# GpSimd's merge and bias additions in pieces of 256 columns instead of one operation of 1024

## The edit

Each of the three operations on 128 x 1024 elements becomes four on 128 x 256, one for each tile. The semaphore is raised by the last of the four, so what others wait for comes after the whole group as before; the waits are the same.

```diff
 def merge(n):
     e.wait_ge(s_dvYB, U * (G0 + n + 1) + OFF)
-    v, w = (X[:, bass.ds(U * n, U), :], Y[:, bass.ds(U * n, U), :])
-    e.tensor_scalar(flat(w), flat(w), 0.5, None, ALU.mult).then_inc(s_mdvY, 1)
+    for u in range(U):
+        w = tile(Y, U * n + u)
+        i = e.tensor_scalar(w, w, 0.5, None, ALU.mult)
+    i.then_inc(s_mdvY, 1)
     e.wait_ge(s_mdvY, 2 * GRP * (pas // DEPTH) + 2 * n + 1 + OFF)
-    e.tensor_tensor(flat(v), flat(v), flat(w), ALU.add).then_inc(s_mdvY, 1)
+    for u in range(U):
+        v, w = tile(X, U * n + u), tile(Y, U * n + u)
+        i = e.tensor_tensor(v, v, w, ALU.add)
+    i.then_inc(s_mdvY, 1)
 
 def bias_added(n):
     e.wait_ge(s_dvXN, U * (G0 + n + 1) + OFF)
     e.wait_ge(s_prepB, cnt['B'] + 2 + OFF)
-    x = X[:, bass.ds(U * n, U), :]
-    e.tensor_tensor(x, x, brow[:, :].unsqueeze(1).to_broadcast([P, U, D]), ALU.add).then_inc(s_plXB, 1)
+    for u in range(U):
+        x = tile(X, U * n + u)
+        i = e.tensor_tensor(x, x, brow[:, :], ALU.add)
+    i.then_inc(s_plXB, 1)
```

## The program it belongs to

```python
x = x + 0.5 * L0_ffn(layernorm(x))     # two layers: local attention and a gated feed-forward
x = x + L0_attn(layernorm(x))          # linear attention
x = x + 0.5 * L0_ffn(layernorm(x))     # the same two layers again
x = x + 0.5 * L1_ffn(x)                # ternary weights: relu(x W1 + b1) W2 + b2
x = x + L1_attn(x)                     # gated linear attention
x = x + 0.5 * L1_ffn(x)
```

## Baseline

| | |
|---|---|
| time, median of 3 runs | 3018.66 us (3017.36 to 3021.92) |
| the profiled execution | 3016.43 us, span 3014.5 us |
| TensorE (PE) busy | 2908.0 us, 96% |
| VectorE (DVE) busy | 2364.8 us, 78% |
| ScalarE (ACT) busy | 1744.5 us, 58% |
| GpSimd (POOL) busy | 1701.1 us, 56% |
| L2956, halving of Y, 128x1024 | x16, 46.1 us, mean 2884 ns |
| L2958, sum into X, 128x1024 | x16, 39.8 us, mean 2485 ns |
| L2964, bias into X, 128x1024 | x16, 39.1 us, mean 2444 ns |
| L2218, VectorE's subtraction for gT_lo from gT_full | x64, shortest 691, median 693, longest 2767 ns |
| L2264, VectorE's subtraction for hid_lo | x128, shortest 656, median 693, longest 2854 ns |

### Its profile

The page is one execution under the profiler, slowest core; times in us unless marked ns, Lnnn a source line. Parts: engine busy times, 40 slices in busy tenths (PEclk is TensorE's granted clock), DMA queues, the critical chain, the costliest instruction groups (busy, mean ns, idle before and its releaser), DMA issues.

```text
span 3014.5 us, 95364 instructions
## 1 busy us (share of the span) xinstructions
PE 2908.0 (96%) x34226; PEld 2542.4 (84%) x34226; DVE 2364.8 (78%) x6545; ACT 1744.5 (58%) x4600; POOL 1701.1 (56%) x1852
## 2 busy tenths in 40 slices
PE   6999999989999999999999999989999999999899
PEld 5888888878888888887888888878888888888788
DVE  6888887677778787877777787767777888887777
ACT  4777752267778224776777762257777522554445
POOL 7878740088887224334888861058888445337631
PEclk9999999999999999999999999999999999999999
DMA  4121221012212101000121121011211200100001
GB/s 142 44 76 41 49 84 32 25 35 64 48 40 51 37 21 44 12 12 27 36 68 40 42 82 40 24 33 41 69 43 42 67 21 8 29 1 1 1 15 42
DMA packets 178762, 122.64 MB, mean 41 GB/s; under 512 B 27532, under 2 KB 175336, under 8 KB 178024
## 3 DMA queue, kind: packets, MB, share of 16 engines
q1 hardware_dynamic: 177432, 117.77, 14.5%
q10 hardware_dynamic: 1104, 1.90, 0.2%
HBM read 48.29 MB, written 20.98 MB: 23 GB/s over the span
## 4 chain that ended last, share of the span: by engine, by line
PE 84%; DVE 7%; issue 3%; POOL 3%; DMA 1%; SPq 1%; ACT 1%; DVEq 0%; POOLq 0%; ACTq 0%
PE bank L384 7%; PE bank L386 7%; PE bank L385 7%; PE pair_bank L581 6%; PE scores L533 5%; PE scores L384 5%; PE scores L385 5%; PE scores L386 5%; PE bank L499 3%; PE pair_bank L384 2%; PE pair_bank L827 2%; PE pair_bank L826 2%; PE pair_bank L825 2%; PE scores L776 2%; PE scores L775 2%
## 5 line engine op out<-in xcount | busy, mean ns | idle before, releaser
L2809 POOL TENSOR_TENSOR prob<-prob,rsum 128x384 f32<-128x384 f32 x504 | 446.6, 915 | 241.7 <-DVE rsum L1991 241.7
L1304 ACT ACTIVATE prob<-prob,nmax 128x192 f32<-128x192 f32 x1024 | 452.0, 443 | 153.8 <-DVE nmax L1985 153.8
L1532 ACT ACTIVATE gate<-scores,bias 128x512 f32<-128x512 f32 x192 | 132.2, 689 | 505.7 <-PE scores L386 505.6
L2796 POOL TENSOR_TENSOR rn<-ss,mhalf 128x16 f32<-128x16 f32 x128 | 375.3, 2932 | 10.7
L384 PE MATMUL bank<-wqkv_hi,hT_hi 128*128 128x512 f32 x768 | 334.7, 436 | 8.0 <-DVE hT_lo L1924 3.7
L2803 POOL TENSOR_TENSOR qk<-rot_t 128x512 f32<-128x512 f32 x256 | 322.6, 1280 | 19.4 <-DVE ss L1958 13.0
L1985 DVE CUSTOM_DVE_ANT_0 prob<-scores,masks,rn 128x192 f32<-128x192 f32 x768 | 267.5, 414 | 72.1 <-PE scores L533 70.6
L2777 POOL TENSOR_TENSOR rstd<-meanvar,eps 128x4 f32<-128x4 f32 x48 | 11.0, 229 | 534.9 <-DVE meanvar L1916 534.8
L386 PE MATMUL bank<-wqkv_hi,hT_lo 128*128 128x512 f32 x768 | 305.3, 398 | 0.0
L385 PE MATMUL bank<-wqkv_lo,hT_hi 128*128 128x512 f32 x768 | 302.8, 394 | 0.0
L384 PE MATMUL scores<-gT_hi,w_hi 128*128 128x512 f32 x576 | 227.6, 395 | 2.6 <-DVE gT_lo L2218 2.1
(11 more groups left out here) (356 smaller groups left out, 9572.5 us busy)
## 6 DMA issues: line engine op xcount, KB each, us to landing
Vlo<-V SPq DMA_DIRECT2D x256, 64.0 KB, 2.0
Vhi<-V SPq DMA_DIRECT2D x256, 64.0 KB, 2.0
H<-Y SPq DMA_DIRECT2D x128, 64.0 KB, 1.8
H<-ya SPq DMA_DIRECT2D x128, 64.0 KB, 1.8
yb<-Y SPq DMA_DIRECT2D x128, 64.0 KB, 1.6
HB<-Y SPq DMA_DIRECT2D x32, 256.0 KB, 2.8
HB<-yb SPq DMA_DIRECT2D x32, 256.0 KB, 3.0
raw<-in_L_ffn_wqkv SPq DMA_DIRECT2D x4, 1536.0 KB
```

The lines of the kernel that those rows point to most:

```text
L1304: e.activation(pb, pb, ACT.Exp, bias=nm[r][:, x:x + 1], scale=-1.0, accum_out=sums[r][:, x:x + 1]).then_inc(s_acEX[gi], 1)
L2796: e.tensor_tensor(rn[u][:, :], ss[u % 2][:, :], mhalf[:, :], ALU.pow).then_inc(s_plRN, 1)
L2809: e.tensor_tensor(pair, pair, rs[:, 2 * gi:2 * gi + 2].unsqueeze(2).to_broadcast([P, 2, KW]), ALU.mult).then_inc(s_plPN[gi], 1)
```

## Measured

New time over old: 0.9981, so close to no change.

| | before | after |
|---|---|---|
| median of 13 runs each, side by side | 3019.48 us (3017.23 to 3024.48) | 3014.97 us (3010.55 to 3017.21) |
| the profiled execution | 3016.43 us, span 3014.5 us | 3012.16 us, span 3010.4 us |
| TensorE busy | 2908.0 us | 2906.1 us |
| VectorE busy | 2364.8 us | 2331.7 us |
| GpSimd busy | 1701.1 us | 1751.7 us |

The ratio is 0.9981 with a 95% interval of 0.9974 to 0.9989: faster by 3.3 to 7.9 us by the interval, by 4.5 us (0.15%) by the medians.

The account below looks back on a forecast made before the run. TensorE was taken to bound the kernel wherever the change acts; 3018.7 us less 2.9 us of TensorE's wait at the change-over, plus 0 elsewhere, gave 3015.8 us, between 3011.5 and 3019.5.

Parts of the forecast that it names:

- TensorE bounds it elsewhere, so 0 us there: Stretches 1030 to 1130 us (merges) and 2580 to 2700 us (bias): TensorE always busy, so neither VectorE's nor GpSimd's change shows.
- VectorE is held up at most one piece of 0.74 us: Beside GpSimd's divided operations, VectorE gets in between pieces, at most one 256-column piece of about 0.74 us later.
- GpSimd pays 24 us more: Four pieces take 2.95 us against 2.45: about 0.5 us for each of 48 operations, absorbed by GpSimd's idle time.
- 2.9 us come back at the change-over: After the last merge: small pieces return most of VectorE's lost 4.2 us, and TensorE regains its 2.9 us gT_lo wait.
- TensorE can regain only its own wait: At the change-over, TensorE's gain is limited to its own 2.9 us, though VectorE loses about 4.2 us.
- The way to the other side: At the change-over, more GpSimd starts and VectorE collisions lengthen merge and bias work; TensorE waits some 2 us more: 3021 us.
- the 0.2% that had been called no change: Whole kernel: a time change within 0.2% (6 us) counts as same, chance 0.85; faster 0.1, slower 0.05.

## Looking back

### Why the prediction was right, and where it was off

**Main cause, shown.** The kernel went from 3019.48 to 3014.97 us (ratio 0.9981, 0.9974 to 0.9989) because one stall went away, at the change-over from the last gated feed-forward to the ternary one. There GpSimd ran its last merge (the halving of Y and its sum into X) and two bias additions back to back on 1024 columns, VectorE's cast and subtractions of the same time stood behind them (2.6 us for a cast of 0.42, 5.56 us for two subtractions of 0.69), and TensorE waited 2.9 us for gT_lo, which, like hid_lo, is the remainder of a tile that VectorE subtracts for it. In pieces of 256 columns VectorE gets its turn between them, the wait is gone from the trace, and this place is passed 3.28 us sooner. With only the bias additions in pieces the kernel took 3015.59 us (0.9982), as fast as the full change beside it (3015.63 us). With only the other 15 merges in pieces it took 3021.97 us against 3019.93 before (1.0003, 0.9994 to 1.0012).

**"TensorE bounds it elsewhere, so 0 us there" held.** TensorE is busy for 100.00 of 100 us and 118.91 of 120 us in the stretches of the merges and the bias, before and after alike, while VectorE's busy time in the kernel fell by 33.1 us (2364.8 to 2331.7) and GpSimd's rose by 50.6. The 15 other merges in pieces took 11.6 us off VectorE and nothing measurable off the time (1.8 us faster to 3.6 us slower by the interval).

**"VectorE is held up at most one piece of 0.74 us" held.** Beside the pieces of the sum, VectorE's subtraction for gT_lo took at most 1.11 us where it had taken 2.77, which is 0.42 us over its median of 0.69; the longest for hid_lo fell from 2.85 to 1.12, and the longest cast beside a piece took 0.96 us in place of 0.42. One subtraction of 1.66 us is left in the trace, but it stands beside a GpSimd operation that the change does not touch:

```profile
1811.03 1.45 POOL L2726 TENSOR_TENSOR rot<-rot,scales 128x512 f32<-128x512 f32 x1 [7.36 <-DMA scales<-in_L_ffn_k_scale]
```
```profile
1811.36 1.66 DVE L2218 TENSOR_TENSOR gT_lo<-gT_full,gT_hi 128x512 fp32r<-128x512 f32 x1
```

The Trainium skill, "SBUF — State Buffer", section "SBUF: two separate sides", says that a VectorE operation with two SBUF inputs and a GpSimd operation that reads SBUF share one pair of ports, and that whichever starts first keeps it for its whole instruction. For the sum and the bias the trace agrees: a VectorE subtraction issued during the 2.45 us sum ended 0.54 us after it. For the halving, which reads SBUF too, it does not: such subtractions took their usual 0.69 us in its midst, as the last section shows, and the measurement decides.

**"GpSimd pays 24 us more" was a term of the wrong size.** It paid 50.6 us. The price of a piece, 0.74 us, was taken from another 256-column operation of the same engine; the pieces here took 0.88 us (sum), 0.96 us (bias) and 1.01 us (halving) on average. The shortest sum and bias pieces are 0.72 us, so those pieces by themselves were priced well; the shortest halving piece is 0.85 us, so that one was priced too low. The rest comes with VectorE's work beside them: the 16 sum pieces that met no cast, no scaling and no subtraction of two SBUF tiles took 0.72 to 0.75 us, the 48 that met one 0.92 us on average. In one early merge the four sum pieces took 3.71 us, where 2.95 had been worked out. No TensorE wait hangs on it, so it cost no time.

**"2.9 us come back at the change-over" had the right place; its size was a little low.** In the trace 3.28 us came back. The wait of 2.9 us was the largest part of it but not all; the first matmul behind the wait also took 0.50 us where the next of its form took 0.40, and what the other 0.3 us are is not shown. That TensorE can regain only its own wait was therefore slightly too strict. The forecast of 3015.8 us stood 0.8 us above the median of the changed kernel. Part of that closeness is luck: 4.5 us were gained where 2.9 were summed, and the sum started from 3018.7 us, the median of three runs, where thirteen runs gave 3019.5.

What is gained above 3.3 us goes along with TensorE's clock. In one trace with the same wait of 2.9 us left in place, the granted clock over the 4 us that follow was 0.57 of full speed, and the place took 1.48 us longer than in the kernel before, where the clock stayed at 1.00. As an estimate from these two traces, removing the wait is worth 4.8 us (3.28 + 1.48) where that happens. The mean clocks of the executions fit: with the wait in place it was 0.994 or less in 15 of 33 executions of the kernel before and in 5 of 11 with only the other 15 merges in pieces, and in none of the 35 executions with the bias additions in pieces, alone or in the full change. Among the executions at 0.995 the kernel before took 3019.4 us on average (17 executions), the one with the bias additions alone in pieces 3016.2 (5) and the full change timed beside them 3015.9 (7): 3.2 to 3.5 us, as the trace of the change-over says. That the lower clocks come from this one wait was seen in one trace only and is otherwise not shown.

**The cause was told too narrowly.** The prediction put the stall down to the two bias additions. The last merge is the other half of the same queue: with it alone in pieces gT_lo got through ahead of the bias additions, the 2.9 us were gone and the kernel took 3016.88 us (0.9988, 0.9979 to 0.9997), with 0.72 us of a new TensorE wait for the next hid_lo, now behind the undivided bias. In the traces this place is passed 2.13 us sooner with the merge alone in pieces and 3.20 us sooner with the bias alone. These are not shares of a sum: each takes away the same wait.

**The way to the other side did not come.** GpSimd's work at this place did get longer (last halving to the end of the second bias addition: 11.1 us before, 15.8 after), but VectorE's operations pass between the pieces, and what TensorE waits for comes earlier. The gain of 0.15% by the medians and 0.19% by the ratio ended inside the 0.2% that had been called no change; the interval, 0.11 to 0.26%, reaches past it.

### What to carry to other kernels

Look for an engine off the path whose long operations stand back to back beside VectorE work that TensorE needs next; what shorter pieces are worth is TensorE's wait there, not the VectorE time that they release: here 33 us were released and some 3.3 to 4.5 us gained. Where several long operations make one queue, dividing the ones directly ahead of the needed result may be enough; here the bias additions alone gave 3.20 of 3.28 us. Price the pieces with the other engine busy beside them (0.88 to 1.01 us instead of 0.74), and each kind of operation by its own.

### What the runs showed of the hardware that was not expected

Not every GpSimd operation holds VectorE for its whole length. From the timelines of GpSimd and VectorE in the kernel before, a merge in the fourth layer run:

```profile
2451.03 2.78 POOL L2956 TENSOR_SCALAR Y<-Y 128x1024 f32<-128x1024 f32 x1 [1.21 <-DVE Xn L2206]
2453.89 2.45 POOL L2958 TENSOR_TENSOR X<-X,Y 128x1024 f32<-128x1024 f32 x1
```
```profile
2452.38 0.69 DVE L2250 TENSOR_TENSOR hid_lo<-hid,hid_hi 128x512 fp32r<-128x512 f32 x1
2452.99 1.10 DVE L2216 CAST gT_hi<-gT_full 128x512 fp32r<-128x512 f32 x1
2454.12 2.77 DVE L2218 TENSOR_TENSOR gT_lo<-gT_full,gT_hi 128x512 fp32r<-128x512 f32 x1
```

During the halving, which reads one tile and a constant, a subtraction of two SBUF operands takes its usual 0.69 us and a cast 1.10 us; during the sum, which reads two tiles, the same kind of subtraction is held to the end, 2.77 us. This is so throughout the kernel before: 17 subtractions of two SBUF operands ran beside a halving, 16 of them wholly inside it, and took 0.68 to 0.69 us; all 12 beside a sum took 2.75 to 2.77 us and all 15 beside a bias addition 2.77 to 2.85 us. The casts were stretched by the halving too, up to 1.26 us. So it was the sums and the bias additions that held VectorE's subtractions, and dividing the halving had the least to give; whether it was needed at all was not tried separately.

VectorE's subtraction for gT_lo with one operand in PSUM was not stretched: in the kernel after, 28 of its 31 executions ran beside pieces of the sum or the bias and took 673 to 680 ns, while the one that reads both operands from SBUF took up to 1112 ns beside pieces of the sum. In the kernel before only one of the 31 met an undivided sum, for 0.38 us of its 0.68, and none a bias addition, so that case is hardly tested. And a single wait of 2.9 us of TensorE was followed in one trace by a stretch at a granted clock of 0.57, and in another, with the same wait, by one at full speed.
